# Attention without row tiles: values transposed from key tiles, source rows added by an accumulating transfer

**Profile.** The page is one execution under the profiler, slowest core; times in us unless marked ns, Lnnn a source line. Parts: engine busy times, 40 slices in busy tenths (PEclk is TensorE's granted clock), DMA queues, the critical chain, the costliest instruction groups (busy, mean ns, idle before and its releaser), DMA issues.

```text
span 1308.0 us, 25521 instructions; the slowest of 8 cores (1277.5 to 1308.0 us)
## 1 busy us (share of the span) xinstructions
PE 1094.9 (84%) x9348; PEld 724.4 (55%) x9348; DVE 602.7 (46%) x1309; ACT 447.2 (34%) x584; POOL 355.1 (27%) x374
## 2 busy tenths in 40 slices
PE   3777775999999999999999502999798979997996
PEld 2565554756565656565656201756465646655563
DVE  1555566445555555555552610162525333451525
ACT  3888895525252525252423100121111211121210
POOL 3111221222232323232322113041515242433324
PEclk9878786999999999999999855999999989998998
DMA  9998987969494949495947598073988399838521
GB/s 212 174 208 189 179 204 151 309 207 163 107 149 110 156 106 159 101 151 123 166 97 148 76 306 284 1 254 118 171 210 241 111 169 262 276 64 210 136 103 64
DMA packets 71639, 216.69 MB, mean 166 GB/s; under 512 B 14291, under 2 KB 14419, under 8 KB 69206
## 3 DMA queue, kind: packets, MB, share of 16 engines
q0 software_dynamic: 44960, 114.86, 48.3%
q1 hardware_dynamic: 21414, 88.97, 21.7%
q10 hardware_dynamic: 5136, 11.14, 2.4%
HBM read 237.86 MB, written 110.23 MB: 266 GB/s over the span
## 4 chain that ended last, share of the span: by engine, by line
PE 51%; DMA 18%; DVE 13%; issue 7%; POOL 5%; ACT 5%; DVEq 1%; SPq 0%; another core or an unknown queue 0%; POOLq 0%; ACTq 0%
PE ps L595 12%; PE ps L620 12%; PE ps L1034 10%; PE ps L1027 8%; DMA out<-os,xgs 6%; PE ps L1045 4%; DMA y_d<-sf 4%; ACT es L377 3%; POOL rs_s L451 2%; DMA srcb<-srcTB 2%; DVE st_s L383 2%; DMA xg_d<-hi,si_s 2%; DVE ga L1112 2%; DVE st_s L384 2%; DMA sb<-srcP 2%
## 5 line engine op out<-in xcount | busy, mean ns | idle before, releaser
L595 PE MATMUL ps<-ut,w_s 128*128 128x256 bf16 x2048 | 243.0, 275 | 19.4 <-ACT hq L692 16.2
L620 PE MATMUL ps<-w_s,hq 128*128 128x512 bf16 x1024 | 226.4, 379 | 0.0
L595 PEld LDWEIGHTS ps<-ut,w_s 128*128 128x128 bf16 x2048 | 190.4, 98 | 59.8 <-issue 30.9
L451 POOL TENSOR_TENSOR rs_s<-vee_s,mh_s 128x1 f32<-128x1 f32 x88 | 82.2, 934 | 431.4 <-DVE vee_s L386 427.7
L377 ACT ACTIVATE es<-ps,negm_s 128x1280 bf16<-128x1280 f32 x128 | 162.4, 1328 | 50.4 <-PE ps L334 50.1
L1034 PE MATMUL ps<-xt,w1e 128*128 128x320 bf16 x1024 | 156.8, 307 | 27.3 <-DVE ab L1101 25.3
L620 PEld LDWEIGHTS ps<-w_s,hq 128*128 128x128 bf16 x1024 | 98.2, 98 | 120.1 <-issue 6.8
L1027 PE MATMUL ps<-xt,w1e 128*128 128x320 bf16 x1024 | 152.7, 303 | 13.6 <-ACT xt L1058 8.2
L692 ACT ACTIVATE hq<-ps,b1t_s 128x256 bf16<-128x256 f32 x256 | 120.1, 474 | 120.9 <-PE ps L595 120.0
L1045 PE MATMUL ps<-w2e,ab 128*128 128x512 bf16 x640 | 144.0, 379 | 0.0
L1034 PEld LDWEIGHTS ps<-xt,w1e 128*128 128x128 bf16 x1024 | 102.2, 100 | 71.8 <-issue 29.7
(11 more groups left out here) (113 smaller groups left out, 997.5 us busy)
## 6 DMA issues: line engine op xcount, KB each, us to landing
pw_d<-mw POOLq DMA_DIRECT2D x15, 2048.0 KB, 19.8
w1e<-pw_d SPq DMA_DIRECT2D x5, 4096.0 KB, 39.2
w_s<-w POOLq DMA_DIRECT2D x16, 1024.0 KB, 14.9
w1e<-mw POOLq DMA_DIRECT2D x12, 1024.0 KB
xg_d<-hi ACTq DMA_DIRECT2D x1, 10880.0 KB, 53.6
xgs<-xg_d SPq DMA_DIRECT2D x8, 1360.0 KB, 12.0
sf<-srcP SPq DMA_DIRECT2D x20, 512.0 KB, 11.8
w2e<-pw_d SPq DMA_DIRECT2D x5, 2048.0 KB, 51.0
```

Source lines behind the costliest of these rows:

```text
L451: self.ge.tensor_tensor(self.RS[k], self.VE[k], self.MH, ALU.pow).then_inc(done, 1)
L595: mm = te.matmul(PS[:, n % 2, 0:256], self.W1[:, dc, 128 * hc:128 * hc + 128], self.UT[:, dc, :], start=(dc == 0), stop=(dc == DC - 1))
L620: mm = te.matmul(PS[:, 4 + 2 * k + hf, :], self.HQ[:, hc, 128 * k:128 * k + 128], self.W2[:, hc, 512 * hf:512 * hf + 512], start=False, st ...
```

**Old kernel.**

| | us |
|---|---|
| time, median of 3 runs (lowest, highest) | 1307.56 (1302.87, 1315.59) |
| time of the profiled execution | 1309.6 |
| its span, slowest core (all cores) | 1308.0 (1277.5 to 1308.0) |
| TensorE busy | 1094.9 (84%) |
| VectorE busy | 602.7 (46%) |
| ScalarE busy | 447.2 (34%) |
| GpSimd busy | 355.1 (27%) |

**Task.**

```python
def _L0_attn_ref(src, ln1_g, ln1_b, ln2_g, ln2_b, W1, b1, W2, b2):   # H = 16 heads of 64, W = 256
    qkv = src.reshape(B, S, H, d_head).transpose(0, 2, 1, 3)
    attn = _sliding_attn(qkv, qkv, qkv, W)          # |key - query| <= 256, softmax, times values
    attn = attn.transpose(0, 2, 1, 3).reshape(B, S, D_MODEL)
    x = _layernorm(src + attn, ln1_g, ln1_b)
    ff = jnp.maximum(x @ W1 + b1, 0.0) @ W2 + b2    # 1024 -> 4096 -> 1024
    return _layernorm(x + ff, ln2_g, ln2_b)

x = L0_attn_src                                     # [2, 8192, 1024] float32
x = _layernorm(x + _L0_attn_ref(x, ...))
x = _layernorm(x + _L0_ffn_ref(x, ...))             # 8 experts, top 2 per token
```

**Change tried.** Attention loads no f32 rows. TensorE transposes each key tile back, by eight 128x128 transposes, into a part of the PSUM bank that the value product of that group uses, and VectorE copies it to `vtok`; for the first six key tiles this is done before the loop. The value product runs three units behind the scores instead of two, the eviction comes every two units instead of every three or two, and its product is written to a tile `yt` that is stored to `y_d`: that is `attn` alone. The rings of keys and values have 9 and 8 tiles instead of 7 each. The weight loads no longer leave two for the feed-forward stage. In the feed-forward stage, once `y_d` is read back to `u`, GpSimd issues a transfer from the source that adds to `u`, and the norm waits for it.

```diff
+NK, NV, NY = 9, 8, 3
+FIRST = (2, 0, 1, 3, 4, 5)
...
+    def pe_first_values(self, m):
+        te, kt = self.te, FIRST[m]
+        te.wait_ge(self.c_k[kt % NK], 16)
+        if m >= 2:
+            te.wait_ge(self.s_vt, m - 1)
+        for dc in range(DC):
+            mm = te.matmul(self.PSB[:, 6 + m % 2, 128 * dc:128 * dc + 128], self.SRCB[:, kt % NK, dc, :], self.IDENT,
+                           is_transpose=True, start=True, stop=True)
+        mm.then_inc(self.s_tv, 1)
...
-            if n >= 2:
-                p = n - 2
+            if n >= 3:
+                p = n - 3
                 i, hp = divmod(p, 8)
-                g = 3 * i + hp // 3
-                bank = 6 + g % 2
+                q, kt = hp // 2, i + 6
+                bank = 6 + q % 2
...
+                    if kt < NKT:
+                        if q == 0:
+                            te.wait_ge(self.c_k[kt % NK], 16 * (kt // NK + 1))
+                        for x in range(2):
+                            te.matmul(self.PSB[:, bank, 768 + 128 * x:896 + 128 * x], self.SRCB[:, kt % NK, 2 * q + x, :],
+                                      self.IDENT, is_transpose=True, start=True, stop=True)
...
     def dve_ln1_stats(self, t):
-        self.ve.wait_ge(self.c_u[t % 4], 16 * (t // 4 + 1))
+        self.ve.wait_ge(self.c_us[t % 4], 16 * (t // 4 + 1))
         self.dve_stats(t % 2, self.U[t % 4], self.s_va1, self.v)
...
-                y = self.SF[:, (i + 2) % 6, 64 * h0:64 * (h0 + nh)]
-                add = ve.tensor_add(y, y, self.TMP[:, k, 0:64 * nh])
...
+                if kt < NKT:
+                    copy = ve.tensor_copy(self.VTOK[:, kt % NV, 4 * q:4 * q + 4, 0:64],
+                                          self.PSB[:, bank, 768:1024].rearrange("p (h d) -> p h d", d=64))
...
-    def pool_value(self, kt):
-        ge, sl = self.ge, kt % 7
-        ge.wait_ge(self.c_sf[kt % 6], 16 * (kt // 6 + 1))
-        ge.tensor_copy(self.VTOK[:, sl, :, 64:65], self.VONES[:, kt:kt + 1].unsqueeze(1).broadcast_to([128, H, 1]))
-        ge.tensor_copy(self.VTOK[:, sl, :, 0:64],
-                       self.SF[:, kt % 6].rearrange("p (h d) -> p h d", h=H)).then_inc(self.s_vt, 1)
...
+    def pool_residual(self, t):
+        ge = self.ge
+        ge.wait_ge(self.c_u[t % 4], 16 * (t // 4 + 1))
+        ge.dma_start(out=self.U[t % 4], in_=self.d_srcP[HALO + 128 * t:HALO + 128 * t + 128, :],
+                     accum_op=ALU.add).then_inc(self.c_us[t % 4], 16)
...
     def pool_ffn(self):
         ge = self.ge
-        ge.wait_ge(self.s_pv, NU)
-        ge.wait_ge(self.s_y, NT)
-        self.pool_weights(14)
-        self.pool_weights(15)
         ge.wait_ge(self.c_g2, 32)
         self.pool_sb(0)
         self.pool_sb(1)
+        self.pool_residual(2)
+        self.pool_residual(3)
...
                 self.pool_precast(piece)
                 piece += 1
                 self.pool_scatter(pa)
+            if more and b:
+                self.pool_residual(na)
             if more:
                 self.pool_rstd(na % 2, na, self.s_va1, self.s_rs1)
+            if more and b:
+                self.pool_residual(nb)
             if b:
                 self.pool_scatter(pb)
```

More of the change, by code:

```diff
@@ L173, in sbuf @@
         self.RS = [con(f"rs{k}_s", [128, 1], F32) for k in range(4)]
-        self.RD = [con(f"rd{k}_s", [128, 6], F32) for k in range(2)]
+        self.RD = [con(f"rd{k}_s", [128, 4], F32) for k in range(2)]
         g = self.G = {}
@@ L209, in sbuf @@
         a = Bump(RA, SBUF_END)
[L210 to L217, removed]
+        self.SRCB = at("srcb", [128, NK, DC, 128], BF16, a.take(NK * 2048))
+        self.VTOK = at("vtok", [128, NV, H, 65], BF16, a.take(NV * 2080))
+        self.YT = at("yt", [128, NY, D], F32, a.take(NY * 4096))
+        self.ES = at("es", [128, 4, 1280], BF16, a.take(4 * 2560))
+        self.ONESF = at("onesf_s", [1, 128], F32, a.take(512))
+        self.IDENTF = at("identf_s", [128, 128], F32, a.take(512))
         b = Bump(RA, SBUF_END)
@@ L260, in sems @@
         sem = self.nc.alloc_semaphore
-        self.s_peek, self.s_qk0, self.s_qk, self.s_pv = sem("s_peek"), sem("s_qk0"), sem("s_qk"), sem("s_pv")
+        self.s_peek, self.s_tv, self.s_qk0, self.s_qk, self.s_pv = sem("s_peek"), sem("s_tv"), sem("s_qk0"), sem("s_qk"), sem("s_pv")
         self.s_t8, self.s_f1, self.s_f2q, self.s_f2 = sem("s_t8"), sem("s_f1"), sem("s_f2q"), sem("s_f2")
@@ L270, in sems @@
         self.s_idf, self.s_mrow, self.s_negm, self.s_mk = sem("s_idf"), sem("s_mrow"), sem("s_negm"), sem("s_mk")
-        self.s_ev, self.s_y, self.s_u1 = sem("s_ev"), sem("s_y"), sem("s_u1")
+        self.s_ev, self.s_u1, self.s_vt = sem("s_ev"), sem("s_u1"), sem("s_vt")
         self.s_va1, self.s_va2, self.s_va3, self.s_va4 = sem("s_va1"), sem("s_va2"), sem("s_va3"), sem("s_va4")
@@ L276, in sems @@
         self.v, self.vd = Order(self.nc, "s_v"), Order(self.nc, "f_v")
-        self.s_vt, self.s_sb, self.s_ga0 = sem("s_vt"), sem("s_sb"), sem("s_ga0")
+        self.s_vo, self.s_sb, self.s_ga0 = sem("s_vo"), sem("s_sb"), sem("s_ga0")
         self.s_rs1, self.s_rs2, self.s_rs3, self.s_rs4 = sem("s_rs1"), sem("s_rs2"), sem("s_rs3"), sem("s_rs4")
@@ L282, in sems @@
             sem("c_id"), sem("c_att"), sem("c_gate"), sem("c_g1"), sem("c_g2"), sem("c_b2"))
-        self.c_k = [sem(f"c_k{k}") for k in range(7)]
-        self.c_sf = [sem(f"c_sf{k}") for k in range(6)]
-        self.c_ys = [sem(f"c_ys{k}") for k in range(3)]
+        self.c_k = [sem(f"c_k{k}") for k in range(NK)]
+        self.c_ys = [sem(f"c_ys{k}") for k in range(NY)]
         self.c_w1, self.c_w2 = sem("c_w1"), sem("c_w2")
         self.c_u = [sem(f"c_u{k}") for k in range(4)]
+        self.c_us = [sem(f"c_us{k}") for k in range(4)]
         self.c_sb = [sem(f"c_sb{k}") for k in range(2)]
@@ L303, in sems, with pe_scores @@
         self.f_y, self.f_acc, self.f_va, self.f_rs, self.f_fo = sem("f_y"), sem("f_acc"), sem("f_va"), sem("f_rs"), sem("f_fo")
+    def pe_scores(self, n):
+        te = self.te
+        i, hp = divmod(n, 8)
+        b0 = 3 * (n % 2)
+        if hp == 0:
+            for kt in range(0 if i == 0 else i + 4, i + 5):
+                te.wait_ge(self.c_k[kt % NK], 16 * (kt // NK + 1))
+        if n >= 2:
+            te.wait_ge(self.s_ex, n - 1)
+        for m, (j, hf) in enumerate(((4, 0), (1, 1), (0, 0), (2, 1), (1, 0), (3, 1), (2, 0), (4, 1), (3, 0), (0, 1))):
+            col = 896 * hf + 128 * j
+            if m == 9:
+                te.wait_ge(self.s_qk0, n + 1)
+            mm = te.matmul(self.PS[:, b0 + col // 512, col % 512:col % 512 + 128],
+                           self.SRCB[64 * hf:64 * hf + 64, (i + j) % NK, hp, :],
+                           self.SRCB[64 * hf:64 * hf + 64, (i + 2) % NK, hp, :],
+                           start=True, stop=True)
+            if m == 0:
+                mm.then_inc(self.s_qk0, 1)
+            if m == 9:
+                mm.then_inc(self.s_qk, 1)
+    def pe_first_values(self, m):
[7 more added lines that the diff above has]
+        mm.then_inc(self.s_tv, 1)
     def pe_attention(self):
@@ L310, in pe_attention @@
             te.wait_ge(self.c_k[k], 16)
-        te.matmul(PS[:, 0, :], self.SRCB[0:64, 2, 0, :], self.SRCB[0:64, 0:4, 0, :],
+        te.matmul(PS[:, 3, :], self.SRCB[0:64, 2, 0, :], self.SRCB[0:64, 0:4, 0, :],
                   start=True, stop=True).then_inc(self.s_peek, 1)
+        self.pe_scores(0)
         te.wait_ge(self.s_idf, 1)
         te.wait_ge(self.s_mrow, 1)
-        te.matmul(PS[0:1, 1, 0:128], self.MROW, self.IDENTF, is_transpose=True,
+        te.matmul(PS[0:1, 4, 0:128], self.MROW, self.IDENTF, is_transpose=True,
@@ L316, in pe_attention @@
                   start=True, stop=True).then_inc(self.s_peek, 1)
         te.wait_ge(self.s_mrow, 2)
-        te.matmul(PS[:, 1, 0:1], self.ONESF, self.MROW[0:1, :], start=True, stop=True).then_inc(self.s_peek, 1)
+        te.matmul(PS[:, 4, 0:1], self.ONESF, self.MROW[0:1, :], start=True, stop=True).then_inc(self.s_peek, 1)
+        self.pe_first_values(0)
+        self.pe_first_values(1)
         te.wait_ge(self.s_negm, 1)
-        for n in range(NU + 2):
+        self.pe_scores(1)
+        for m in range(2, len(FIRST)):
+            self.pe_first_values(m)
@@ L322, in pe_attention @@
+        for n in range(2, NU + 3):
             if n < NU:
[L323 to L327, removed]
-                if n >= 2:
[L329 to L341, removed]
@@ L342, in pe_attention @@
-            if n >= 2:
-                p = n - 2
+                self.pe_scores(n)
+            if n >= 3:
+                p = n - 3
                 i, hp = divmod(p, 8)
-                g = 3 * i + hp // 3
-                bank = 6 + g % 2
+                q, kt = hp // 2, i + 6
+                bank = 6 + q % 2
                 if hp == 0:
                     te.wait_ge(self.s_vt, i + 5)
-                if hp % 3 == 0 and g >= 2:
-                    te.wait_ge(self.s_ev, g - 1)
```

(103 more changed lines are left out.)

**Effect.** Change in run time: +8.6%.

The kernel after the change takes 1418.43 us (median of 4 runs, 1416.95 to 1429.06) beside 1306.46 us for the kernel before: the ratio is 1.0863, with a 95% interval of 1.0786 to 1.094. It is slower by 112 us. Some executions run in a slower state, with a lower granted clock on a die; ratios and intervals leave them out, and medians keep them.

A forecast was written before the change was run, and what follows sets the result against it. It took ScalarE's exponential to bound attention and TensorE the feed-forward stage: 1307.6 - 10 (attention) + 102 (six blocks) + 5 (first block) = 1405 us, lowered to 1395 us, range 1325 to 1440.

The forecast's parts named there:

- Attention gains 10 us: Attention stage: shorter ScalarE waits for TensorE's scores, against 12 us of added transposes; credited with 10 us.
- the sum: Whole kernel: 1307.6 - 10 for attention + 102 for six feed-forward blocks + 5 for the first block = 1405 us.
- The added transfer lands 18 us after the scatter, and TensorE stands about 14 us for the first tile: Feed-forward block: scatter ends at 510.16, accumulated rows land near 528, norm ends near 533; TensorE stands about 14 us.
- The second tile's transfer, issued only after GpSimd's step of the first tile's norm, costs 3 us more: Feed-forward block, second tile: its transfer is issued after GpSimd's step of the first norm; estimated 3 us more.
- six blocks were put at 102 us: Feed-forward stage: six blocks at 17 us each, 102 us in all.
- The first block costs 5 us: First feed-forward block: its transfers follow two loads; cost about 5 us.
- The queue may hold less, hence 1395 in place of the sum, 1405: GpSimd's queue in the feed-forward stage may hold less, so the forecast was set at 1395 us, not 1405.
- The queue is served in order: GpSimd's queue: read as served in order, so the added transfer waits behind the weight cast (19.7 us) and scatters (15.9 us).
- The other side: Feed-forward transfer not held, lands within 4 us; attention regains most of 24.7 us; 1285 us; faster by over 1%: 0.10.

**Why the prediction was right.**

The prediction said slower, 1395 us within 1325 to 1440; the kernel took 1418.43 us beside 1306.46, ratio 1.0863. **The main cause is the transfer that adds the source rows in the feed-forward stage: it is issued 4 us behind a weight cast of 2 MB, lands 20.3 us after its issue (median of the first of each block), and TensorE, which bounds that stage (before, it was busy 457.5 us of the 472.5 us from the first to the last instruction of the stage's first matrix product), stands 13 to 23.5 us in each of six blocks until the norm behind it is done.** With the two transfers of each block issued ahead of the cast and the scatters, and nothing else changed, the kernel took 1307.6 us, the time before; with the scatters ahead of them and only the cast behind, 1.0128 of the time before.

Point by point, with the times of core 4, which was the slowest after the change:

- *Attention gains 10 us.* Right in kind, short in size: it gained 17.0 us. In a stretch of 160 us ScalarE's idle time, nearly all of it waits for TensorE's scores, fell from 24.9 to 17.5 us (10 us over 128 units at 1.40 us in place of 1.48), and the first exponential came 5.9 us earlier, at 18.65 in place of 24.55 us. TensorE's first product, which waits for the first key tiles, began at 14.83 in place of 19.77 us; before the change 2.41 MB, mostly row loads, moved on SyncE's queue beside these tiles in the first 20 us. The earlier start was not in the sum, and no run separates the parts of this gain.
- *The added transfer lands 18 us after the scatter, and TensorE stands about 14 us for the first tile.* Right in mechanism, 3 us short in size. In one block the transfer landed 19.5 us after its issue, the norm took 4.9 us from start to end as forecast, and ScalarE's cast and the hand-offs, which the sum left out, took another 1.4 us before the transposes. TensorE also came to the transposes 4.8 us after the scatter there, where it came 9.4 us after it in the block read before the change. The waits for the first tile were 23.5, 18.4, 21.1, 15.0, 13.3 and 12.9 us, 17.4 on average.
- *The second tile's transfer, issued only after GpSimd's step of the first tile's norm, costs 3 us more.* Wrong, this term was over-sized: TensorE waited 0 to 0.7 us for it. It was issued when the cast had landed, and in all six blocks its norm began 5.4 to 5.6 us after the issue (416.28 and 421.71 in one), while TensorE still worked on the products that the first wait had put off. The two errors cancel, which is luck: six blocks were put at 102 us, and the waits come to 106.2 us.
- *The first block costs 5 us.* It cost nothing: its transfers were issued at 225.25 and 229.00, no cast was ahead, and the transposes at 244.91 had no wait.
- *The queue may hold less, hence 1395 in place of the sum, 1405.* This discount was not borne out. Two costs were missing instead. From the first to the last instruction of the first matrix product, the same 3540 instructions of TensorE took 24.2 us more, at a mean granted clock of 0.89 in place of 1.00. About half of this lies right behind the six waits: from the transposes of the first tile to those of the second it took 53.7 us over six blocks in place of 39.3, of which 1.8 us are longer waits, so 12.6 us. And TensorE's waits for ScalarE in the first matrix product grew from 11.1 to 29.9 us; ScalarE's own waits for VectorE's gate grew from 18.5 to 30.4 us, but no run shows that these are the reason. In all, TensorE's idle time in this stretch grew by 123.6 us and its busy time by 24.2 us, together 147.8 us; the rest of the stage got 4.2 us shorter. That the time still came near the sum is luck in part: these two costs, 43 us, stood against a longer gain in attention, the 5 us of the first block and 8 us gained after the first matrix product. Core 4 lost 122.4 us, and the time 112 us, because another core, 3, was the slowest before.
- *The queue is served in order.* Only half of the story. In one block the cast landed at 495.9, the scatters behind it at 495.9 and 497.2, and the transfer behind these at 499.6 us. But with plain transfers of the same rows issued on SyncE's queue while the cast ran, the first of a block still landed 11.0 to 14.2 us after issue, and the kernel took 1382.44 us; at GpSimd's place the same plain transfers took 14.6 to 22.3 us, and the kernel 1400.25 us. For 6 us nothing of SyncE's queue moved, and then both queues took turns packet for packet (86 and 86 in 2 us). So a transfer behind the cast was late on either queue. The Trainium skill, "DMA: Bandwidth & Descriptors", section "Issuing engines are not separate DMA queues", says that transfers started by different engines run on the same 16 DMA engines and interleave; the equal packet counts agree with it, and the 6 us before them do not look like it.
- *The other side: the transfer lands within 4 us, and the time is 1285 us.* It did not come about, but its numbers were near: with the transfers left out the ratio was 0.9803 (interval 0.9668 to 0.9938), two executions of 1283.56 and 1290.85 us.
- That an accumulating transfer might be slow by itself was not weighed. Overwriting in place of adding, at the same place, gave 1400.25 us in one run, so the addition is a small part of the loss.

**What to carry to other kernels.**

A load that moves into a stage which another engine bounds is priced by what stands ahead of it when it is issued, and not by its size alone. Here 512 KB, added to a tile, landed 16.7 to 22.8 us after issue behind a 2 MB cast, and 5.5 to 9.7 us after issue ahead of it. Before adding a transfer to an engine that also issues bulk transfers, find in the timeline the last bulk issue ahead of it and the moment its data is needed, and put it ahead of the bulk one, if nothing waits for that one soon. Another queue was no way round the bulk transfer that was already in flight. And count what is left when the order is right: with the transfers ahead of the cast the kernel took 1307.6 us, which is the time before the change, although attention had gained 17 us; TensorE still waited 22.6 us for the transposes.

**What the hardware showed that was not expected.**

TensorE's granted clock falls during such a wait and does not return with the first instruction. Stretches of one feed-forward block after the change, in which TensorE waited from 484.9 to 506.0 us for the tile with the added rows (length, busy time and instructions of TensorE, its weight loads, VectorE, ScalarE and GpSimd, then the granted clock, DMA share and GB/s):

```profile
480.00:484.00 4.00, 3.84 (x20) 1.68 (x19) 0.00 (x0) 0.71 (x2) 1.07 (x2) 1.00 0.96 117
484.00:488.00 4.00, 0.89 (x5) 0.20 (x2) 0.00 (x0) 0.00 (x0) 0.00 (x0) 0.90 1.02 118
488.00:492.00 4.00, 0.00 (x0) 0.00 (x0) 0.00 (x0) 0.00 (x0) 0.00 (x0) 0.50 1.02 149
...
504.00:508.00 4.00, 1.98 (x11) 1.28 (x12) 1.24 (x6) 1.92 (x2) 1.29 (x3) 0.50 0.78 131
508.00:512.00 4.00, 4.00 (x13) 1.46 (x12) 2.84 (x5) 0.14 (x1) 2.21 (x2) 0.61 0.35 139
512.00:516.00 4.00, 3.95 (x25) 2.01 (x25) 1.28 (x1) 1.35 (x2) 0.15 (x1) 1.00 0.00 0
```

TensorE was busy at 1.00 (2.4 GHz), stood, and fell to 0.50 (1.2 GHz). Back at work it stayed there, eight transposes taking 1.01 us in place of 0.61, and was at 1.00 again from 512 on. So each of these waits costs about 2 us more than its length, 12.6 us over six. A shorter wait did the same in the next block: after 3.41 us for ScalarE, up to 547.57 us, the granted clock from 548.6 to 552.0 us was 0.51.

In attention the clock went the other way: its mean from 30 to 185 us was 0.90 in place of 0.82, with TensorE busy 122.7 us in place of 117.4. How much of attention's gain comes from it was not tested.

Also unexpected was how little the addition itself costs. With no cast ahead, the norm began 5.4 to 5.6 us after the issue of an accumulating transfer of 512 KB and 3.7 to 4.0 us after that of a plain one, in six blocks each.
